# First expert stage and rotary attention joined by token halves, with rotary rounds per query tile

### What is the reference?

```python
x = x + attn0(layernorm(x))                       # gated linear attention
# first expert stage: 8 experts, inner width 256, on all tokens
h = silu(einsum('btd,edf->betf', x, Wg)) * einsum('btd,edf->betf', x, Wu)
x = x + einsum('bte,betd->btd', weights, einsum('betf,efd->betd', h, Wd))
# rotary attention: 16 heads of 16, causal
xn = layernorm(x); r = xn
xn = xn * rsqrt(mean(xn * xn) + eps) * rms_w
q, k, v = xn @ wq + bq, xn @ wk + bk, xn @ wv + bv
q, k = apply_rope(q), apply_rope(k)
probs = softmax(where(causal, q @ k.T / 4, -inf))
x = x + (probs @ v) @ wo + bo + r
# second expert stage: 16 experts of inner width 176 and a shared one of 352
x = x + moe1(layernorm(x))
```

### What does the change do?

The last six chunks of the first expert stage are done as twelve units, six for the tokens of the first half and then six for those of the second. While the six units of the second half run, each engine does a piece of the rotary attention's first half between them (`aside`): adding the experts, moments, roots on GpSimd, normalising, transposing, and projecting and rotating keys and queries. The slots of those six chunks come free with the second half, and 2 chunks of the next stage, not 4, are split before the rotary attention. The four rounds become eight, four for the first query tile (two key tiles each) and then four for the second (four key tiles each). The second half's chain stands between the first scores. The copy of the attention's normalised input for the residual is computed by GpSimd for the core's own tiles only, and the inverse sums go in three parts, two for the second query tile.

```diff
-NEXT = 4
+NEXT = 2
+TAIL = 6
@@ experts, scalar (vector and tensor have the same form)
-        for c in range(chunks):
+        for c in range(units):
...
-            if c + ahead < chunks:
-                gate(c + ahead)
+            if following(c, ahead) is not None:
+                gate(following(c, ahead))
+            if c > chunks:
+                aside(act, c - chunks)
@@ experts, tensor
-        for c in range(chunks):
-            if c + 2 < chunks:
+        for c in range(units):
+            if c + 2 < units:
                 spread(c + 2)
-            if 1 <= c < chunks - ahead:
-                up(c + ahead)
+            if c >= 1 and following(c, ahead) is not None:
+                up(following(c, ahead))
+            if c > chunks:
+                aside(pe, c - chunks)
             if c >= 1:
                 down(c - 1)
-        down(chunks - 1)
+        if tail:
+            aside(pe, tail)
+        down(units - 1)
@@ build
-                                       {c - (5 if c < CH0 else 4): c for c in range(RING, CH0 + NEXT)}, 4)
+                                       {**{c - 5: c for c in range(RING, CH0)}, CH0 - 4: CH0, CH0 - 2: CH0 + 1}, 4, TAIL,
+                                       {CH0 - 3: CH0, CH0 - 1: CH0 + 1, **{c - 1: c for c in range(CH0 + 2, CH0 + TAIL)}})
@@ rotary_attention
+QUNITS = (((0, 1), (2, 3)), ((0,), (1,), (2,), (3,)))
+ROUNDS = tuple((t, slot) for slot in range(NS) for t in range(NST))
+PARTS = ((0, 0, NST), (1, 0, LAST), (1, LAST, NST))
...
+    key_bank = lambda r, j: bank(6 if ROUNDS[r][1] == 0 else 4 + (keys_ahead(r) + j) % 3)
...
+        step = Chain(pool, s["roots"])
+        pool.wait_ge(s["var_eps"], 2)
+        step(pool.tensor_scalar(r0[half].bitcast(u32), ve[half].bitcast(u32), -0.5, GUESS, ALU.mult, ALU.add))
+        for source, result in ((r0, lnv), (lnv, r0), (r0, roots)):
+            step(pool.tensor_tensor(n1[half], source[half], source[half], ALU.mult))
+            step(pool.tensor_tensor(n2[half], n1[half], ve[half], ALU.mult))
+            step(pool.tensor_scalar(n1[half], n2[half], -0.5, 1.5, ALU.mult, ALU.add))
+            step(pool.tensor_tensor(result[half], n1[half], source[half], ALU.mult))
...
+    def scalar_beside(act, j):
+        if j == 1:
+            act.wait_ge(cleared, 1)
+        if j == 3:
+            turned_high(act, 0)
+        if j == 4:
+            keys_high(act, 0)
+        if j == 5:
+            act.preload_act_table_set(LN_EXP_SET)
...
+    def vector_beside(dve, j):
+        if j == 1:
+            dve.wait_ge(cleared, 1)
+            dve.wait_ge(ready["small"], 48)
+            add_experts(dve, 0, 2, s["x_in"])
+            moments(dve, 0)
+        if j == 2:
+            dve.wait_ge(s["rstd0"], 1)
+            normalised(dve, 0)
+        if j == 3:
+            rest(dve, 0)
+        if j == 4:
+            keys_turned(dve, 0)
+        if j == 5:
+            keys_rest(dve, 0)
+            queries_turned(dve, 0)
...
+        queries_rest(dve, 0)
+        values_kept(dve, 0)
+        add_experts(dve, 1, 2, s["x_in"])
+        moments(dve, 1)
...
+        roots_of_second()
+        normalised(dve, 1)
+        maxima(0, 0)
+        maxima(0, 1)
+        maxima_split(0)
+        rest(dve, 1)
+        maxima(1, 0)
+        maxima_turned(0)
+        maxima(1, 1)
+        maxima_split(1)
+        keys_turned(dve, 1)
+        queries_turned(dve, 1)
+        keys_rest(dve, 1)
+        for r in range(len(ROUNDS)):
...
+    def tensor_beside(pe, j):
+        if j == 1:
+            pe.wait_ge(cleared, 1)
+        if j == 3:
+            transposed(pe, 0)
+        if j == 4:
+            project(pe, 0, k_bank(0), W1KA, s["k_psum"])
+        if j == 5:
+            project(pe, 0, q_bank(0), W1QA, s["q_psum"])
+        if j == 6:
+            values(pe, 0)
...
+        for r in range(len(ROUNDS)):
+            units = len(score_units(r + 1)) if r + 1 < len(ROUNDS) else 0
+            keys(r, 0)
+            if r >= 1:
+                weighted(r - 1, key_tiles(r - 1) - 1)
+            if units > 2:
+                scores(r + 1, 2)
+            if r == 0:
+                values(pe, 1)
...
+            if r + 1 < len(ROUNDS):
+                maxima_turned(r + 1)
+            else:
+                sums(1)
+            for j in range(key_tiles(r) - 1):
+                weighted(r, j)
+            if r + 2 < len(ROUNDS):
+                scores(r + 2, 0)
+                scores(r + 2, 1)
```

More of the change, by code:

```diff
@@ L591, in linear_attention, with experts @@
     return {"sync": sync, "gpsimd": gpsimd, "scalar": scalar, "vector": vector, "tensor": tensor, "added": added}
-def experts(nc, ctx, kept, tag, x, tiles, psum, con, conb, stream, first_chunk, chunks, small, n_exp, route_weights, early, rounded, ahead):
+def experts(nc, ctx, kept, tag, x, tiles, psum, con, conb, stream, first_chunk, chunks, small, n_exp, route_weights, early, rounded, ahead, tail=0, late=()):
     n = tiles * P
@@ L623, in experts, with following @@
     logits = bank(6)[:, 0:tiles * n_exp]
+    units = chunks + tail
+    late = dict(late)
+    downs = stream.downs(first_chunk)
+    chunk_of = lambda c: c if c < chunks else c - tail
+    half_of = lambda c: None if c < chunks - tail else int(c >= chunks)
+    width = lambda c: n if half_of(c) is None else n // 2
+    tokens = lambda c: slice(0, n) if half_of(c) is None else of(half_of(c))
+    shared = lambda c: n < T or c >= chunks
     spread_of = {}
     spreads = []
-    for c in range(chunks):
-        if not (n_exp == E0 and c % (F0 // P)):
+    for c in range(units):
+        if not (n_exp == E0 and chunk_of(c) % (F0 // P)):
             spreads.append(c)
         spread_of[c] = len(spreads) - 1
+    def following(c, distance):
+        return c + distance if c + distance < chunks else late.get(c)
     def gpsimd(pool):
@@ L755, in low @@
             dve.wait_ge(s["h_hi"], c + 1)
-            dve.tensor_tensor(h_lo[c % HB][:, :], h[c % HB][:, :], h_hi[c % HB][:, :].bitcast(f32), ALU.subtract).then_inc(s["h_lo"], 1)
-        for c in range(chunks):
+            part = slice(0, width(c))
+            dve.tensor_tensor(h_lo[c % HB][:, part], h[c % HB][:, part], h_hi[c % HB][:, part].bitcast(f32), ALU.subtract).then_inc(s["h_lo"], 1)
+        for c in range(units):
             dve.wait_ge(s["gated"], c + 1)
@@ L799, in spread @@
                     pe.wait_ge(s["scaled"], spreads[m - 1])
-                pe.matmul(bank(6 + m % 2)[:, 0:n], sel[:, c * P:(c + 1) * P], wT[:, :], start=True, stop=True).then_inc(s["spread_psum"], 1)
+                block = slice(chunk_of(c) * P, (chunk_of(c) + 1) * P)
+                pe.matmul(bank(6 + m % 2)[:, 0:width(c)], sel[:, block], wT[:, tokens(c)], start=True, stop=True).then_inc(s["spread_psum"], 1)
         def down(c):
-            slot = stream.of(first_chunk + c)
+            slot = stream.of(first_chunk + chunk_of(c))
             pe.wait_ge(s["h_lo"], c + 1)
-            for t in range(tiles):
+            first = (half_of(c) or 0) * HT
+            for t in range(first, first + width(c) // P):
                 out = psum[:, t * D:(t + 1) * D]
                 dn = slice(2 * KC * P, 2 * KC * P + D)
-                tt = slice(t * P, (t + 1) * P)
-                last = mm3(pe, out, h_hi[c % HB][:, tt], h_lo[c % HB][:, tt], slot.hi[:, dn], slot.lo[:, dn], c == 0 and t % 2 == 0, c == chunks - 1)
+                tt = slice((t - first) * P, (t - first + 1) * P)
+                last = mm3(pe, out, h_hi[c % HB][:, tt], h_lo[c % HB][:, tt], slot.hi[:, dn], slot.lo[:, dn], c == 0 and t % 2 == 0, chunk_of(c) == chunks - 1)
             last.then_inc(stream.s["used"], 1)
@@ L1006 @@
[L1006 to L1016, removed]
+PROBS = 6
@@ new lines, with score_units, key_tiles @@
+PARTS = ((0, 0, NST), (1, 0, LAST), (1, LAST, NST))
+A1_SEMS = ("x_in stats moments var_eps ln_var rstd0 roots chain xr shift xT_psum xT_hi xT_lo "
+           "k_psum q_psum v_psum v_sb k_prod q_prod k_rot q_rot krot_hi krot_lo qrot_hi qrot_lo stack_psum ks qs_act qs_dve "
+           "score_psum max parts mT_psum mT mT_dve key_psum prob ot_psum o_raw picked residual sum_psum recip inv_psum o_t o_hi o_lo o_lo_pool wo_psum x_out")
+def score_units(r):
+    return QUNITS[ROUNDS[r][1]]
+def key_tiles(r):
+    return (ROUNDS[r][1] + 1) * (NT // NS)
@@ L1019, in sb, with scores_ahead, keys_ahead, rotary_halves @@
+def scores_ahead(r):
+    return sum(len(score_units(i)) for i in range(r))
+def keys_ahead(r):
+    return sum(key_tiles(i) for i in range(r))
+def rotary_halves(nc, ctx):
     def sb(name, shape, dt=f32):
         return ctx.enter_context(nc.sbuf_tensor(f"a1_{name}", shape, dt))
-    w, wo, sel, rope, cols, rows, vs, mparts, ready = weights
-    st, mv = sb("st", [P, NT, 6]), sb("mv", [P, NT, 2])
-    ve, lnv, r0, n1, n2, roots = (sb(k, [P, 2, NT]) for k in ("ve", "lnv", "r0", "n1", "n2", "roots"))
@@ L1033, in rotary_attention @@
[L1033 to L1040, removed]
```

(176 more changed lines are left out.)

739 lines of the change are left out of this document (294 added, 445 removed).

### Where does the old version spend its time?

How to read it: one execution, slowest core, us unless ns; L and a number is a source line. 1 busy time by engine, 2 the same in 40 slices (tenths; PEclk the granted TensorE clock), 3 DMA queues, 4 the chain that set the end, 5 groups by cost and what they waited for, 6 DMA issues and landing times.

```text
span 255.2 us, 4616 instructions; the slowest of 8 cores (252.3 to 255.2 us)
## 1 busy us (share of the span) xinstructions
PE 231.7 (91%) x1648; PEld 185.0 (72%) x1648; DVE 179.1 (70%) x443; ACT 127.5 (50%) x251; POOL 124.7 (49%) x137
## 2 busy tenths in 40 slices
PE   7599998799999999999589879998969989999994
PEld 2488866387787888889259445555738979999994
DVE  3769677758796755546778887883485989974473
ACT  2459873242534444335351446757525556666341
POOL 7407870201999364539700367305513079998200
PEclk9869999999999999999999979999999999999999
DMA  5999400691023232326600000000039604660001
GB/s 122 301 313 305 157 3 0 175 289 44 0 62 125 63 110 78 94 92 179 194 0 0 0 3 1 0 4 1 3 89 251 218 1 125 189 183 2 3 0 41
DMA packets 10166, 24.35 MB, mean 95 GB/s; under 512 B 1824, under 2 KB 3360, under 8 KB 10016
## 3 DMA queue, kind: packets, MB, share of 16 engines
q1 hardware_dynamic: 10144, 24.07, 32.2%
HBM read 23.80 MB, written 0.26 MB: 94 GB/s over the span
## 4 chain that ended last, share of the span: by engine, by line
PE 61%; DVE 19%; POOL 7%; ACT 5%; issue 3%; DMA 3%; SPq 1%; DVEq 0%; ACTq 0%
PE psum L71 14%; PE psum L72 14%; PE psum L73 14%; PE psum L1420 3%; DMA con<-in_con 3%; POOL ring_lo L164 2%; DVE psum L1272 2%; PE psum L1458 2%; PE psum L1444 2%; PE psum L527 2%; PE psum L800 2%; POOL l_w_lo L117 2%; PE psum L1447 1%; DVE x_gat L732 1%; POOL l_wo_lo L117 1%
## 5 line engine op out<-in xcount | busy, mean ns | idle before, releaser
L164 POOL TENSOR_TENSOR ring_lo<-ring_raw,ring_hi 128x128 fp32r<-128x128 f32 (+2 forms) x96 | 88.9, 959 | 59.7 <-ACT ring_hi L158 22.9
L71 PE MATMUL psum<-x_xT_hi,ring_hi 128*128 128x256 f32 (+1 forms) x166 | 56.8, 342 | 0.4 <-POOL ring_lo L164 0.4
L72 PE MATMUL psum<-x_xT_lo,ring_hi 128*128 128x256 f32 (+1 forms) x166 | 53.6, 323 | 0.0
L73 PE MATMUL psum<-x_xT_hi,ring_lo 128*128 128x256 f32 (+1 forms) x166 | 53.5, 323 | 0.0
L756 DVE TENSOR_TENSOR x_h_lo<-x_h,x_h_hi 128x256 fp32r<-128x256 f32 (+1 forms) x41 | 40.6, 991 | 2.0 <-ACT x_h_hi L681 2.0
L663 ACT ACTIVATE x_sil<-psum 128x256 f32<-128x256 f32 (+1 forms) x41 | 18.9, 466 | 44.7 <-PE psum L73 44.7
L732 DVE TENSOR_TENSOR x_gat<-psum,x_sil 128x256 f32<-128x256 f32 (+1 forms) x41 | 21.5, 525 | 25.6 <-PE psum L73 24.9
L158 ACT ACTIVATE ring_hi<-ring_raw 128x768 fp32r<-128x768 f32 x41 | 33.6, 839 | 5.2 <-DMA ring_raw<-in_f 5.2
L71 PEld LDWEIGHTS psum<-x_xT_hi,ring_hi 128*128 128x128 f32 x166 | 31.5, 190 | 3.2 <-POOL ring_lo L164 0.7
L73 PEld LDWEIGHTS psum<-x_xT_hi,ring_lo 128*128 128x128 f32 x166 | 31.2, 188 | 2.8
L72 PEld LDWEIGHTS psum<-x_xT_lo,ring_hi 128*128 128x128 f32 x166 | 31.4, 189 | 2.3
(11 more groups left out here) (307 smaller groups left out, 416.9 us busy)
## 6 DMA issues: line engine op xcount, KB each, us to landing
ring_raw<-in_f SPq DMA_DIRECT2D x41, 384.0 KB, 4.3
l_rope<-in_rope SPq DMA_DIRECT2D x1, 1092.5 KB, 11.8
e_sel<-in_sel SPq DMA_DIRECT2D x1, 800.0 KB, 13.6
l_w_raw<-in_w SPq DMA_DIRECT2D x1, 768.0 KB, 5.9
con<-in_con SPq DMA_DIRECT2D x1, 528.5 KB, 7.0
x<-in_x SPq DMA_DIRECT2D x2, 256.0 KB, 3.4
a_w_raw<-in_w SPq DMA_DIRECT2D x1, 512.0 KB, 7.2
e_sel<-in_sel SPq DMA_DIRECT2D x1, 512.0 KB, 8.0
```

The lines of the kernel that those rows point to most:

```text
L71: pe.matmul(out, w_hi, x_hi, start=first, stop=False, skip_group_check=True)
L72: pe.matmul(out, w_hi, x_lo, start=False, stop=False, skip_group_check=True)
L73: return pe.matmul(out, w_lo, x_hi, start=False, stop=last, skip_group_check=True)
L164: last = pool.tensor_tensor(self.of(c).lo[:, part], self.of(c).raw[:, part], self.of(c).hi[:, part].bitcast(f32), ALU.subtract)
```

### How long did it take before?

| What | Value |
|---|---|
| Time, median of 3 | 257.57 us (256.94 to 257.81) |
| The profiled execution | 257.28 us, span of its slowest core 255.2 us |
| Spans of the 8 cores | 252.3 to 255.2 us |
| Mean granted TensorE clock, by core | 0.970 to 0.993 |
| PE busy | 231.7 us (91%), 1648 matmuls |
| DVE busy | 179.1 us (70%) |
| ACT busy | 127.5 us (50%) |
| POOL busy | 124.7 us (49%) |
| Chain that ended last | PE 61%, DVE 19%, POOL 7%, ACT 5% |

### Faster or slower?

Run time went up by 6.6%.

| | Before | After |
|---|---|---|
| Time, median | 257.51 us (10 runs) | 274.22 us (10 runs, 273.28 to 276.59) |
| Ratio | | 1.0661 (95% interval 1.0629 to 1.0694): slower |
| Profiled execution, its slowest core's span | 257.28 us, 255.2 us | 275.56 us, 273.5 us |
| Mean granted clock by core | 0.970 to 0.993 | 0.937 to 0.973 |

From the page of the kernel after (core 6, the slowest): busy time and share of the span by engine, then busy tenths and granted clock in 40 slices of 6.8 us.

What follows compares the result with a forecast made beforehand. TensorE is full in both expert stages; between them a chain of waits leaves it about 13 us of needed work in 29.4. Gains 10.6 - 4.6 + 2 = 8 us give 249.6, shaded to 250.2, range 245.5 to 255.5.

Steps and rivals of the forecast that it cites:

- a border read too late: First round of the kernel before: the prediction put its start at 151.90 us, and reckoned its gain from there.
- 0.6 that had been allowed for stalls: Whole kernel: 249.6 us shaded to 250.2 for stalls where the expert units' lead shrinks and GpSimd computes roots.
- The rounds, charged 4.6 us more: Eight rounds for four of 29.4 us: same columns, plus second half's rotation and values and one key bank, 4.6 us.
- The way named as the strongest one to slower: Eight rounds over 5.3 us each by serial handovers, clock falling in gaps: loop 13 us more, 259.5; slower overall 0.11.
- The end of the experts, forecast at 128.8 us: First expert stage: halved chunks add 1.4 us, first half's projections and transposes 4.9, so it ends near 128.8 us.
- From the experts' end to the first round, 12.5 us forecast: Second half's addition, moments, roots, normalising, then first maxima and more: 12.5 us, first round starting near 141.3.
- the 10.6 that were forecast: Joining first half's chain and projections with the last expert units: first round starts 10.6 us earlier, near 141.3.
- The tail was to lose 2 us: Tail of 5.3 us behind the rounds: loses the wide reciprocals and half the projection, 2 us less.

### Why the prediction failed

The kernel took 274.22 us where 250.2 was predicted (245.5 to 255.5). The main cause is the eight rounds: from first to last exponential they take 48.2 us (median of the cores) where the four took 30.3, because two chains of handovers across engines stand in every round and the short rounds no longer cover them. On the slowest cores the forecast missed the span by 25.7 us: 13.5 in the rounds, 9.5 at the experts' end, 3.7 behind the rounds, and 1.75 in a border read too late, less 2.2 for the stretch from the experts to the first round and 0.6 that had been allowed for stalls.

- **The rounds, charged 4.6 us more, cost 18 us more.** This is the step that failed. The sum held that eight shorter rounds have the same columns and added a flat charge for the second half's work and for the single key bank; serial handovers came in only as the unlikely way out. Each round contains two chains across engines: the stack of keys and queries is multiplied, copied by ScalarE or VectorE, and only then scored; and the maxima of the scores are split, transposed, copied into the stack, and only then come the products that the exponentials need. Rounds of half the size hold half the work to cover a chain of the same length, and there are twice as many. Without the copies and waits of the maxima the span of the exponentials fell from 48.2 to 38.3 us, and with the stacks a round earlier as well to 32.4, so the two chains, with the copies of the maxima and the lower clock that went with their gaps, make up 15.8 us (0.6 of it is a stack that moved ahead of the rounds). The four rounds without the handover of the maxima took 27.0 us, so like for like 5.4 us remain with the finer rounds, where the second half's rotation and values also stand. Taken one by one the chains don't add up: with the maxima handed over, moving the stacks earlier took 1.8 us from the rounds and nothing from the time (267.70 us against 267.77).
- **A shared PSUM bank tied the two chains together.** The turned maxima lay in the bank of the stacks, so in the first rounds TensorE waited 1.87 us for ScalarE's copy of a stack that is used two rounds later. Moving three of the turned maxima to a free bank, with all work kept, took 6.5 us off the time (267.77 us). The prediction has no term for these waits.
- **The way named as the strongest one to slower was the right one, and too small.** It said that serial handovers would hold rounds of over 5.3 us, and that the clock would fall in gaps, so that the loop costs 13 us more, and gave 259.5 us (its own terms add up to 258.6). The rounds took 6.2 us each on the slowest core (49.5 over 8). There the mean granted clock was 0.79, so part of the stretch ran at 1.2 GHz and not at 2.4; TensorE had waited 1.87 us before the transposition in each of the first two rounds. Core 3 kept 0.96 and still needed 43.9 us from first to last exponential, where its four rounds had taken 30.6: TensorE was busy 34.6 us and not 28.5, and idle 9.3 and not 2.1. So on this core, at nearly full clock, about 7 us are waits and 6 are added or slower work; the step from 43.9 to the median of 48.2, 4.3 us, goes with the lower clock. With both chains out the clock in the rounds was 1.00 on all cores. The Trainium skill, "TensorE: Matmul & The Clock Gate", section "A second HAM failure mode: psum-queue depth-cycling", tells of a kernel whose short idle stretches between groups of matmuls made the clock swing between full and half. The trace agrees with that in kind, with 0.79 beside waits of 1.87 us and 1.00 without them.
- **The end of the experts, forecast at 128.8 us, came at 138.3** on the slowest core, and at 135.6 by the median. The 1.4 us for halves and 4.9 for the work beside them were counted; of waits only 0.6 us, for the whole kernel. On core 6 TensorE waited 2.7 us for the activation's low parts; by the code most units of the second half are started only one unit ahead, where whole chunks are started four ahead. It waited 2.3 us for the twelve-step roots on GpSimd (3.6 us from the first step to the last result), and 1.9 us for the low part of a chunk of weights, for whose transfer ScalarE had waited 3.48 us. That is 6.9 of the missing 9.5 us; the rest was not separated, and a stretch of lower clock (0.91 from 108 to 122.5) lies in it. The other seven cores show about 3.1 and 2.3 us of the first two waits and at most 1.1 of the third, and five of them a clock of 0.89 from 122.5 to 138.1.
- **From the experts' end to the first round, 12.5 us forecast, took 10.3.** This was charged too high, by 2.2. But the prediction took 151.90 us as the start of the first round before, which is its second product with keys; the first began at 150.15. So the first round came 1.5 us earlier on the slowest cores (150.15 to 148.65), and by the median of the first exponential 4.0 us (150.6 to 146.6), and not 10.6.
- **The tail was to lose 2 us and grew by 1.7.** From the start of the last exponential to the second expert stage it is 5.0 to 5.1 us on every core before and 6.7 to 7.0 after. The wide reciprocals went, but two parts of the second query tile now go through sums, inverse, spreading, scaling and splitting one after the other, and TensorE waits 1.8 us for the first of them.

Joining without the slower rounds was not built. With the rounds of the change but nothing beside the experts the time was 276.75 us, so the joining as built is worth 2.5 us, out of the 10.6 that were forecast. Nor would the rounds alone have saved the forecast: with both chains left out of the changed kernel, and the copies of the maxima with them, it still took 260.52 us, above the range.

### What carries over to other kernels?

Before a loop is cut into more and shorter rounds, write down the chain across engines that each round contains and multiply its length by the number of rounds; what counts is whether one round's independent work on TensorE covers it, not the columns. When two stages are compared between kernels, put the borders at the same event in both: here a border one product too late made the forecast gain 1.75 us too large. Give values that are handed over in different rounds different PSUM banks, since a bank read by one engine and written by another joins chains that have nothing to do with each other. Work put beside a full engine is free only while the lead of that engine's inputs is kept: here most of the half-size units had a lead of one, and a slow helper in VectorE's order cost TensorE 2.3 us.

### What did the runs show of the hardware?

- Short operations of GpSimd that depend on each other, 4 columns each, came at 0.28 us from start to start where the profile shows each as 0.20 us; the chain of roots is longer than its busy time.
- When TensorE's gaps were taken out of the rounds, its granted clock there rose from 0.82 (median of the cores) to 1.00. In the 12 us behind the tail it was then 0.73 to 0.87; in the tail TensorE had waited 2.0 and 1.2 us. In the kernel before, with waits of 0.2 and 1.2 us there, it was 1.00, and in the change, with 1.8 and 1.2 us, 0.79 to 1.00. The waits alone don't tell which core gets the lower clock; why is open.
- The kernel before, unchanged, took 256.61 us on one chip at a granted clock of 0.97 to 0.99 in nearly all cores and runs, and 266.99 us on another at 0.88 to 0.90. On that second chip the changed kernel with both handovers taken out of the rounds had 0.97 to 0.99. So a chip can lower one kernel's clock and not that of another run beside it; why is open.
